# VectorE's intermediate values live in PSUM, in every phase of a two-layer graph kernel

## What was changed

The intermediate values of VectorE get views in PSUM banks instead of SBUF: the centred and squared rows of all phases, the row sums of phases one and two, the message, the scan's result, the corrected maximum and the raw gain of phase two, and all values of phase three. Sizes, instructions and their order stay. The four long scans of the lists take a constant 1.0 from a PSUM column, broadcast, as their second input. The picks stay in SBUF, and so do `std`, `rec`, the penalties, `h1`, `cand`, `gain` and `pk`.

```diff
-        dc = [v_flat[:, u * GW:(u + 1) * GW].rearrange("p (r d) -> p r d", d=D) for u in range(SLOTS)]
-        dq = v_flat[:, 2 * GW:3 * GW].rearrange("p (r d) -> p r d", d=D)
...
-        cen1, sq1 = room(2 * EW), room(2 * EW)
...
-        msg, local, fixed, gain_raw = room(EW), room(EW), room(EW), room(EW)
...
-        best, cen2, sq2, val, rest = (scr[:, 6 * EW + k * EW:6 * EW + (k + 1) * EW].rearrange("p (k d) -> p k d", d=D)
-                                      for k in range(5))
-        sumd, var, std, rec = (st[:, n, :] for n in range(4))
+        sum2, var, std, rec = (st[:, n, :] for n in range(4))
 
         banks = [ctx.enter_context(nc.psum_tensor(f"bank{k}", [P, 512], F32)) for k in range(8)]
+        sumd = banks[6][:, EW:EW + 2 * NB]
+        dc = [banks[1 + u][:, :].rearrange("p (r d) -> p r d", d=D) for u in range(SLOTS)]
+        dq = banks[3][:, :].rearrange("p (r d) -> p r d", d=D)
+        cen1, sq1 = banks[0][:, :], banks[1][:, :]
+        msg, local, fixed, gain_raw = (banks[b][:, o * EW:(o + 1) * EW] for b, o in ((2, 0), (3, 0), (3, 1), (6, 0)))
+        best, cen2, sq2, val, rest = (banks[b][:, 0:EW].rearrange("p (k d) -> p k d", d=D) for b in (7, 2, 3, 5, 6))
+        one_ps = banks[3][:, 504:505]
...
-            dve.tensor_tensor_scan(run_f, same_prev, ones, 0.0, ALU.mult, ALU.add)
-            dve.tensor_tensor_scan(all_f, same_prev, same_prev, 1.0, ALU.mult, ALU.mult)
-            dve.tensor_tensor_scan(reverse(run_b), reverse(same_next), ones, 0.0, ALU.mult, ALU.add)
-            link(dve.tensor_tensor_scan(reverse(all_b), reverse(same_next), reverse(same_next), 1.0, ALU.mult, ALU.mult))
+            one = one_ps[0:J, :].to_broadcast([J, GE])
+            link(dve.memset(one_ps, 1.0))
+            dve.tensor_tensor_scan(run_f, same_prev, one, 0.0, ALU.mult, ALU.add)
+            dve.tensor_tensor_scan(all_f, same_prev, one, 1.0, ALU.mult, ALU.mult)
+            dve.tensor_tensor_scan(reverse(run_b), reverse(same_next), one, 0.0, ALU.mult, ALU.add)
+            link(dve.tensor_tensor_scan(reverse(all_b), reverse(same_next), one, 1.0, ALU.mult, ALU.mult))
...
             def edge_values(j, u, r, i, ir):
-                S, V, T, Rc = (v[:, 0:NB] for v in (sumd, var, std, rec))
+                S, V, T, Rc = (v[:, 0:NB] for v in (sum2, var, std, rec))
```

## What the kernel has to compute

```python
h = relu(layernorm(x))                                   # all nodes
e_feat = concat([h[src], h[dst], edge_attr_32])          # per edge, 96 wide
v = relu(e_feat @ W1 + b1) @ W2 + b2                     # 96 -> 64 -> 32
x = x + maximum(segment_max(v, dst, num_nodes), h)
h = relu(layernorm(x))
x = x + segment_sum(h[src], dst) / maximum(degree, 1)[:, None]
```

## Baseline

| quantity | value |
|---|---|
| time, median of 3 (lowest to highest) | 1689.64 us (1687.15 to 1691.38) |
| the profiled execution: own time / span | 1692.03 us / 1690.2 us |
| DVE busy | 1263.8 us, 75% |
| POOL busy | 1159.7 us, 69% |
| PE busy | 719.9 us, 43% |
| ACT busy | 413.3 us, 24% |
| POOL, L508, into `edges` (rows at `dst`) | 392 x 998 ns |
| POOL, L508, into `nodes` (rows at `src`) | 392 x 969 ns |
| POOL, L508, into `xs` (running maxima) | 392 x 986 ns |
| shortest / median L508 instruction | 940 / 944 ns |
| POOL's one long wait, before phase three | 23.9 us |

### One profiled run, no edit

The page is one execution under the profiler, slowest core; times in us unless marked ns, Lnnn a source line. Parts: engine busy times, 40 slices in busy tenths (PEclk is TensorE's granted clock), DMA queues, the critical chain, the costliest instruction groups (busy, mean ns, idle before and its releaser), DMA issues.

```text
span 1690.2 us, 34923 instructions
## 1 busy us (share of the span) xinstructions
PE 719.9 (43%) x8542; PEld 503.1 (30%) x8558; DVE 1263.8 (75%) x3604; ACT 413.3 (24%) x1228; POOL 1159.7 (69%) x1188
## 2 busy tenths in 40 slices
PE   4678874000043336665655554122223222222565
PEld 2323331000032224444444333122222222222565
DVE  8589998889943337776777775587778877877898
ACT  0000002553211112221222221233333333433443
POOL 7777777777777777777777773777777777776000
PEclk9999998555565557766777776555555555555555
DMA  4264002884233336666666665522222222221244
GB/s 53 60 177 109 13 14 58 212 210 105 53 67 71 67 63 113 116 114 113 115 117 110 116 117 103 128 50 50 51 51 57 53 48 54 51 51 39 63 121 122
DMA packets 471801, 146.02 MB, mean 86 GB/s; under 512 B 312665, under 2 KB 471483, under 8 KB 471728
## 3 DMA queue, kind: packets, MB, share of 16 engines
q1 hardware_dynamic: 399818, 111.69, 28.4%
q0 software_dynamic: 37632, 19.54, 9.1%
q10 hardware_dynamic: 34278, 14.16, 3.0%
HBM read 82.74 MB, written 62.53 MB: 86 GB/s over the span
## 4 chain that ended last, share of the span: by engine, by line
POOL 67%; issue 24%; DVEq 3%; DVE 3%; DMA 1%; PE 1%; ACT 0%; POOLq 0%; SPq 0%; ACTq 0%
POOL xs L508 23%; POOL edges L508 23%; POOL nodes L508 22%; DVEq L961 1%; DVEq L874 1%; DVE nodes L888 1%; DMA edges<-in_dst 1%; DVE pick L879 1%; PE bank L1179 1%; DVEq L303 0%; DVE nodes L870 0%; DMA nodes<-x_and_last_edge,idx 0%; PE bank L1183 0%; DMA xs<-running_max,idx 0%; DVEq L870 0%
## 5 line engine op out<-in xcount | busy, mean ns | idle before, releaser
L508 POOL DMA_INDIRECT xs<-running_max,idx x392 | 386.7, 986 | 143.0 <-issue 119.2
L508 POOL DMA_INDIRECT edges<-in_x,edges x392 | 391.3, 998 | 126.4 <-issue 123.8
L508 POOL DMA_INDIRECT nodes<-x_and_last_edge,idx x392 | 379.9, 969 | 124.5 <-issue 124.5
L1200 PE MATMUL bank<-step_rows,pick 128*128 128x32 bf16 x7056 | 211.7, 188 | 429.6 <-DVE pick L693 358.6
L1179 PE MATMUL bank<-nodes,scr 128*128 128x256 f32 x588 | 245.2, 601 | 320.2 <-DVE nodes L797 320.2
L1200 PEld LDWEIGHTS bank<-step_rows,pick 128*128 128x128 bf16 x7056 | 200.3, 104 | 441.3 <-ACT step_rows L1089 246.4
L1179 PEld LDWEIGHTS bank<-nodes,scr 128*128 128x128 f32 x588 | 178.1, 312 | 384.4 <-issue 190.3
L693 DVE TENSOR_SCALAR pick<-node_of,edges 128x512 bf16<-128x512 f16 x592 | 177.9, 367 | 16.5 <-PE bank L1151 10.4
L1151 PE MATMUL bank<-pick,edges 128*128 128x512 bf16 x576 | 151.0, 386 | 46.8 <-DVE pick L693 46.3
L1089 ACT ACTIVATE step_rows<-edges 128x96 bf16 x588 | 148.1, 283 | 71.5 <-PE bank L1200 60.8
L693 DVE TENSOR_SCALAR pick<-node_of,rel 128x512 bf16<-128x512 f16 x392 | 144.0, 369 | 1.3 <-issue 1.3
(11 more groups left out here) (146 smaller groups left out, 1123.3 us busy)
## 6 DMA issues: line engine op xcount, KB each, us to landing
x_h_gain_of_edge<-nodes SPq DMA_DIRECT2D x147, 128.0 KB, 2.9
scr<-x_h_gain_of_edge SPq DMA_DIRECT2D x49, 384.0 KB
x_and_last_edge<-scr ACTq DMA_DIRECT2D x48, 264.0 KB, 3.0
nodes<-segment_masks SPq DMA_DIRECT2D x98, 128.0 KB
nodes<-in_x SPq DMA_DIRECT2D x48, 256.0 KB
out<-nodes SPq DMA_DIRECT2D x48, 256.0 KB
x_plus_h<-nodes SPq DMA_DIRECT2D x39, 256.0 KB, 2.7
nodes<-x_plus_h SPq DMA_DIRECT2D x39, 256.0 KB, 5.9
```

Source lines behind the costliest of these rows:

```text
L508: pool.indirect_dma_start(rows(k), None, table, bass.IndirectOffsetOnAxis(ap=index[:, c:c + 1], axis=0)).then_inc(landed, 16)
L1200: ins = pe.matmul(sum_ps[f][:, (q * H4 + h) * D:(q * H4 + h + 1) * D], pick[:, f, q, h * P:(h + 1) * P], step_rows[:, f, q, w * D:(w + 1) ...
```

## Forecast, written ahead of the run

The prediction took GpSimd, issuing 1,176 indirect DMAs, to bound the kernel. Gains of 7 us in phase one, 10 in phase two, 10 in phase three and about 1 in the list scans made about 28 us, for 1662 us, range 1650 to 1680.

## Measured

Run time went down by 2.2%.

The kernel after takes 1651.06 us (median of four runs, 1650.07 to 1652.12) against 1688.66 us before (1687.15 to 1691.38): a ratio of 0.9775, with a 95% interval of 0.9758 to 0.9792. It is faster by 37.6 us.

A forecast was written before the change was run, and what follows sets the result against it.

The forecast's parts named there:

- The bound: Whole kernel: GpSimd's 1,176 indirect DMAs, issued nearly without pause until about 1560 us, set the pace; VectorE follows the gathers.
- The cause: Indirect DMAs starting beside a VectorE instruction with both inputs in SBUF take 1.20 us, beside a one-input reduction 0.94 us.
- The sum: Whole kernel: the expected gains together give about 28 us, for 1662 us.
- list scans and the rest before 290 us: List scans before 290 us: the change gains about 1 us there.
- phase one: Indirect DMAs of phase one: most of about 8 us of excess over 0.94 us each goes, 7 us.
- phase two, with the wait behind it: Indirect DMAs of phase two: most of 13 to 15 us excess goes, 10 us; the wait before phase three stays.
- phase three: Indirect DMAs of phase three: 10 of 17 us of excess go; the unchanged picks keep part.
- the share kept back: Phases one and two: only most of the excess, not all, was expected to go, 7 and 10 us.
- the wait behind phase two: GpSimd's wait before phase three: expected to stay, no gain.
- What stayed: Phase three: the picks stay as they are and keep part of the excess, so 10 of 17 us go.
- PSUM's price on VectorE: VectorE's instructions: durations should hardly move with PSUM operands, since they seem bound by their elements.
- The way to the other side: Phase three and each phase's last groups become VectorE-bound by PSUM's fixed cost, 0.2 us an instruction, ending at 1700 us.

## Looking back

### Why the prediction was right, and which term was too small

**The bound: right.** The prediction said that GpSimd's 1,176 indirect DMAs pace the kernel nearly to its end and that VectorE follows. GpSimd's busy time fell by 38.0 us and the span of the profiled execution by 39.9 us, while the durations of most VectorE instructions did not fall; the chain is still two thirds GpSimd.

**The cause: right, and shown.** It said that a VectorE instruction with both inputs in SBUF holds up an indirect DMA that starts beside it, and that moving one input to PSUM frees it. The main cause of the gain of 37.6 us (1688.7 to 1651.1 us) is just this: above 0.943 us each, the 1,176 indirect DMAs took 48.8 us in sum before and 10.9 us after, 37.9 us less. Four long scans kept their 2.25 us, and the four indirect DMAs beside them fell from about 1.87 to 0.94 us each. In the kernel after, one extra addition of 2.25 us in each of 46 groups took the time to 1718.1 us with both inputs in SBUF and to 1678.4 us with one of them in PSUM, nothing else changed; all 46 indirect DMAs that started during an addition were stretched in the first kernel, and none of 77 in the second. With only the small row sums put back in SBUF, outputs still in PSUM, the time was 1663.3 us, 12.3 us above the kernel after. The strongest other reading, less traffic to SBUF, fell: with the squared rows alone in PSUM, about a third of the moved bytes, the time was 1688.1 us against 1687.2 us before. The change also saved four transfers of 256 KB each way, which was not tried alone; the shorter indirect DMAs leave little of the gain for it. The Trainium skill, in "SBUF — State Buffer", section "Who interferes with whom", states this as a rule: a VectorE instruction with two SBUF inputs contends with a GpSimd instruction that reads SBUF, and one with at most one does not, unless it runs in one of VectorE's faster modes that take both port pairs. The runs agree: 2.39 us against 0.95 us for the indirect DMA beside the extra addition. The indirect DMA does read SBUF, its column of row indices; that this read is what waits was not tried.

**The sum: too small in every term.** The prediction took 28 us, for 1662 us; the time, 1651.1 us, lies at the low end of its range of 1650 to 1680, so the range held by 1 us.

| term | predicted | measured from start times, profiled executions |
|---|---|---|
| list scans and the rest before 290 us | 1 | 4.2 |
| phase one | 7 | 9.9 |
| phase two, with the wait behind it | 10 | 14.1 |
| phase three | 10 | 11.7 |
| sum | 28 | 39.9 |

The step that missed by most of its size is the one on the scans, put at "about 1 us": the timeline before already had four indirect DMAs of 1.83 to 1.88 us beside them, 0.92 us too long each, 3.7 us in all. The prediction counted the excess of the three phases alone, 39 us; before 290 us there were 8.7 us more. The second is the share kept back: "most of the excess to go, 7 and 10 us". In phase one all of 9.4 us went and in phase two 12.8 of 13.7 us; of the 0.9 us left, 0.7 fall on the one subtraction that kept both inputs in SBUF. The third is the wait behind phase two, which was to stay and was shortened from 23.9 to 22.4 us.

**What stayed: right in kind, wrong in name.** It said that the picks would keep part of phase three's excess. Of 17.0 us, 6.4 us stay. By the instruction in flight, 4.2 us of them fall on the maximum of the gathered rows and the packed rows, whose inputs both still come from DMA into SBUF, and only 1.9 us on the picks. So the change left the larger remainder in one instruction, here at the kernel after:

```profile
1295.08 0.43 DVE L918 TENSOR_TENSOR bank<-xs,scr 128x256 f32<-128x256 f32 x1 [0.35 <-DMA xs<-running_max,idx]
1295.13 1.20 POOL L509 DMA_INDIRECT xs<-running_max,idx  x1 [0.30 <-issue]
```

**PSUM's price on VectorE: right.** It said that durations should hardly move. The 128x512 centring went from 640 to 673 ns, the 128x256 instructions of phase three moved by at most 11 ns, the scan of phase two from 650 to 664 ns, and one maximum fell from 664 to 478 ns. The way to the other side, VectorE becoming the bound by a fixed cost for PSUM, did not open. It is a real way, though: 2.25 us more of VectorE in each of 46 groups of phase two, with the indirect DMAs unstretched, cost 27 us.

### What to carry to other kernels

Where a chain of GpSimd instructions sets the pace, compare the shortest of them with the mean and look at what VectorE runs when a long one starts: an instruction with both inputs in SBUF is the first mark, whatever the home of its output. Then it is enough to move one input of each pair to PSUM, even a small one; start with the longest instructions. Take as the gain the whole excess that falls on the instructions you change, as long as GpSimd stays the bound: here 37.9 of 48.8 us went. Keeping the outputs in PSUM did not help where both inputs were in SBUF, and moving the squares, which one-input instructions read, gave nothing. Keep VectorE's own slack in view, for it is the next bound.

### What the runs showed of the hardware

A stretched indirect DMA does not run slower, it waits. In the kernel with the extra addition of two SBUF inputs, 46 indirect DMAs started during an addition, 6 to 1215 ns after it, and all ended 0.81 to 0.82 us after the addition did, so that they took 1.89 to 3.06 us. The undisturbed length is 0.94 us, so the cost is what is left of VectorE's instruction at the DMA's start, less about 0.12 us. The centring of phase one shows the same in the kernel before: 29 indirect DMAs that started during one ended 0.81 to 0.82 us after it. One that starts early pays nearly the whole of VectorE's instruction, and the cost grows faster than the length: the centring of 0.64 us cost about 0.2 us a meeting, scans of 2.26 us 0.93 us, additions of 2.25 us alone 1.6 us.

The order decides. Of the indirect DMAs of the kernel with the extra addition of two SBUF inputs, 29 were already running when an addition began, 32 to 910 ns after them: all kept their 0.94 us. The additions kept their 2.25 us too, but for the two that began 46 and 32 ns into a DMA, with 2.28 and 2.29 us. Before, in phase one:

```profile
388.10 0.94 POOL L508 DMA_INDIRECT edges<-in_x,edges  x1 [0.30 <-issue]
388.25 0.65 DVE L736 SCALAR_TENSOR_TENSOR edges<-st,nodes 128x512 f32<-128x512 f32 x1
```

Here the two-input instruction began 0.15 us into the indirect DMA, and both kept their plain length. The Trainium skill, in "SBUF — State Buffer", section "SBUF: two separate sides", says that whichever starts first holds the shared pair for its whole instruction and that the other blocks fully. For VectorE as the first, the 46 stretched indirect DMAs agree; for the indirect DMA as the first, these two rows and the 29 above differ from it, and they decide here.

Moving one of two inputs does not end every such stretch. Some instructions with one input or none also stretch an indirect DMA, as in the list stage after the change: eight in a row with one large input (49x592 f32 in 0.53 us each; the two indirect DMAs beside them take 1.4 us before the change too), and a memset.

```profile
22.31 3.76 DVE L617 TENSOR_SCALAR nodes<-nodes,edges 49x592 f32<-49x592 f32 x8
23.03 1.41 POOL L509 DMA_INDIRECT edges<-in_x,edges  x1 [0.30 <-issue]
...
24.74 1.45 POOL L509 DMA_INDIRECT edges<-in_x,edges  x1 [0.30 <-issue]
...
73.10 0.91 DVE L689 MEMSET scr<- 128x1024 f32 x1 [0.16 <-issue]
73.36 1.61 POOL L509 DMA_INDIRECT edges<-in_x,edges  x1 [0.30 <-issue]
```

The one-input reductions did not: beside those that sum rows and squares in phase one, 0.94 us was the rule before and after.
